# Down products of units 1 to 15 as seven products of quarters, with x held once and the result added by an accumulating DMA

**Trace summary.** How to read it: one execution, slowest core, us unless ns; L and a number is a source line. 1 busy time by engine, 2 the same in 40 slices (tenths; PEclk the granted TensorE clock), 3 DMA queues, 4 the chain that set the end, 5 groups by cost and what they waited for, 6 DMA issues and landing times.

```text
span 2242.3 us, 42271 instructions; the slowest of 8 cores (2218.0 to 2242.3 us)
## 1 busy us (share of the span) xinstructions
PE 2181.1 (97%) x12978; PEld 1250.7 (56%) x12978; DVE 1369.1 (61%) x2477; ACT 752.4 (34%) x1151; POOL 323.3 (14%) x782
## 2 busy tenths in 40 slices
PE   6999999899999999999999999999999999999997
PEld 4544344344457465665656556565665756566573
DVE  6534544634548667585766758566575766758452
ACT  3323223132233333424333343433424343332321
POOL 4222011020100202012020110203011020200100
PEclk9999999999999999999999999999999999999999
DMA  9998868878559475686848658487775847556470
GB/s 199 155 198 171 201 126 161 212 159 189 164 144 267 114 238 152 196 247 152 248 109 244 188 165 265 116 238 166 208 221 141 262 105 246 169 180 211 122 231 38
DMA packets 292762, 410.24 MB, mean 183 GB/s; under 512 B 137792, under 2 KB 141888, under 8 KB 292544
## 3 DMA queue, kind: packets, MB, share of 16 engines
q1 hardware_dynamic: 157568, 325.13, 47.5%
q0 software_dynamic: 16128, 52.44, 15.0%
q10 hardware_dynamic: 118848, 29.98, 7.2%
HBM read 378.09 MB, written 52.43 MB: 192 GB/s over the span
## 4 chain that ended last, share of the span: by engine, by line
PE 79%; DMA 6%; DVE 5%; issue 3%; ACT 2%; ACTq 1%; POOL 1%; SPq 0%; DVEq 0%; POOLq 0%
PE pf L808 23%; PE pf L704 17%; PE pf L715 13%; PE pa L704 7%; PE pa L596 7%; PE pf L688 5%; PE pf L692 5%; PE pa L661 2%; DMA scr_s<-stage 1%; DMA gu<-wgu 1%; DVE bn L901 1%; DVE bn L902 1%; PE pf L820 1%; DMA xs<-scr_gu 1%; ACTq L1302 1%
## 5 line engine op out<-in xcount | busy, mean ns | idle before, releaser
L808 PE MATMUL pf<-wd_sb,h 128*128 128x512 bf16 x2976 | 644.9, 379 | 0.0
L808 PEld LDWEIGHTS pf<-wd_sb,h 128*128 128x128 bf16 x2976 | 291.0, 98 | 348.4
L704 PE MATMUL pf<-xs,gu 128*128 128x256 bf16 x3072 | 384.3, 272 | 5.3 <-ACT y L1405 5.3
L715 PE MATMUL pf<-xT,gu 128*128 128x512 bf16 x1536 | 362.8, 379 | 1.1 <-DMA gu<-scr_gu 1.1
L704 PEld LDWEIGHTS pf<-xs,gu 128*128 128x128 bf16 x3072 | 298.6, 98 | 68.0 <-issue 19.1
L445 POOL TENSOR_SCALAR stats<-stats 128x1 f32<-128x1 f32 (+2 forms) x158 | 50.8, 321 | 1600.7 <-DVE stats L904 1583.4
L715 PEld LDWEIGHTS pf<-xT,gu 128*128 128x128 bf16 x1536 | 150.2, 98 | 158.0 <-issue 1.3
L1129 DVE TENSOR_TENSOR x<-y,x 128x1024 f32<-128x1024 f32 x64 | 78.4, 1225 | 223.5 <-ACT y L1410 223.5
L1370 ACT ACTIVATE silu<-uw 128x256 bf16<-128x256 f32 x192 | 79.8, 416 | 342.8 <-DVE uw L1043 218.7
L596 PE MATMUL pa<-xT,wqkv_sb 128*128 128x512 bf16 x736 | 171.6, 379 | 3.4 <-DMA wqkv_sb<-wqkv 2.4
L984 DVE TENSOR_TENSOR h<-silu,pf 128x512 bf16<-128x512 bf16 x96 | 65.9, 686 | 159.6 <-PE pf L692 118.7
(11 more groups left out here) (102 smaller groups left out, 2701.4 us busy)
## 6 DMA issues: line engine op xcount, KB each, us to landing
gu<-scr_s SPq DMA_DIRECT2D x672, 256.0 KB, 4.3
gu<-scr_gu SPq DMA_DIRECT2D x192, 256.0 KB, 4.2
x<-x SPq DMA_DIRECT2D x64, 512.0 KB, 6.7
out<-x SPq DMA_DIRECT2D x64, 512.0 KB, 6.1
gu<-wgu POOLq DMA_DIRECT2D x48, 512.0 KB, 11.9
wqkv_sb<-wqkv POOLq DMA_DIRECT2D x12, 512.0 KB, 10.5
gux<-wgu POOLq DMA_DIRECT2D x12, 512.0 KB, 10.0
wd_sb<-wd POOLq DMA_DIRECT2D x24, 256.0 KB, 29.6
```

Of the source, the lines that this page charges most:

```text
L704: ins = eng.matmul(bank[:, 256 * g:256 * g + 256], w[:, o:o + 128], rhs[:, c, :], start=(i < 3 and g == 0 and c == 0), stop=(c == 3), skip ...
L715: ins = eng.matmul(bank[:], w[:, 128 * kc:128 * kc + 128], half(xT3, kc), start=(kc == 0), stop=(kc == KC - 1))
L808: ins = eng.matmul(*down_step(m, kc), start=(i == 0), stop=(i == HCN - 1))
```

**Timings so far.**

| what | value |
|---|---|
| time, median of 3 runs | 2242.15 us (2241.58 to 2244.8) |
| span of the profiled execution, slowest core | 2242.3 us (cores 2218.0 to 2242.3) |
| TensorE busy | 2181.1 us, 97% |
| VectorE busy | 1369.1 us, 61% |
| ScalarE busy | 752.4 us, 34% |
| GpSimd busy | 323.3 us, 14% |
| DMA traffic | 410.24 MB, mean 183 GB/s |

**Computes.**

```python
# x: 32 x 2048 x 1024 f32; 16 heads of 64; attention within segments of 512 rows, dilation 4
x = x + layernorm(attention(layernorm(x)))      # Wq, Wk, Wv, Wo: 1024 x 1024, with biases
x = x + layernorm(ffn(layernorm(x)))
def ffn(x):                                     # int32 weights times 1/127, hidden size 3072
    gate, up = x @ w_gate.T, x @ w_up.T
    h = silu(gate) * up
    return h @ w_down.T
```

**Patch.** The down products of units 1 to 15 go by two slabs (s = 0: tiles 0 and 2; s = 1: tiles 1 and 3). A slab's down product is a 2x2 by 2x2 product of quarters (tile s or s + 2; odd or even hidden chunks; halves of the columns), computed by seven products of 12 matmuls in three banks, Q, R and X. VectorE forms sums of quarters of h for each unit (five a slab; the first slab's in batches, the earlier of them between the work of the gate and up groups), sums of quarters of w_down once, in unit 1, and combines the banks into y (five operations a slab). VectorE's addition of y to x is gone: x2 (x after the attention part) is stored to the output as soon as it is there, and the normalised y is added to it by an accumulating DMA that GpSimd issues. x is held for one unit, the rows of a later unit are loaded twice (once for the first layer norm, once for the attention's residual), and GpSimd's DMA scratch is set to 2048.

```diff
-    nc = bass.Bass("TRN2", target_bir_lowering=False)
+    nc = bass.Bass("TRN2", target_bir_lowering=False, dynamic_dma_scratch_size=2048)
...
+HP = HCN // 2
+SUBS = ((3, 2, 1, 5, 4, 7, 6), (4, 5, 1, 2, 3, 7, 6))
+BATCHES = ((slice(0, 4), slice(4, 8), slice(8, 11), slice(11, 12)),
+           (slice(0, 4), slice(4, 9, 4), slice(5, 10, 4), slice(6, 11, 4), slice(7, 12, 4)))
...
 # GpSimd
+                def fin(p, j):
+                    b, s = rows(p, j)
+                    eng.wait_ge(a_t, 4 * p + place(p, j) + 1)
+                    eng.wait_ge(d_s[j], 16 * (p + 1))
+                    eng.dma_start(out=out_d[b, s, :], in_=y_row(p, j), accum_op=ALU.add).then_inc(d_f[place(p, j)], 16)
...
 # TensorE
+                def product(p, s, n, b, first):
+                    pairs = [*range(7), 8, 9, 10, 7, 11] if p >= ST else range(HP)
+                    for i, q in enumerate(pairs):
...
+                        left, right = factors(n, s, q)
+                        ins = eng.matmul(
+                            sub_bank(p, s, b)[:], left, right, start=(first and i == 0), stop=(i == HP - 1),
+                            skip_group_check=True)
+                    ins.then_inc(t_m, 1)
...
-                    for m in range(4 if p == 0 else 0, 8):
-                        down(p, m)
+                        for m in range(4, 8):
+                            down(m)
+                    else:
+                        downs(p)
...
 # VectorE, in the groups of units 4 on
-                        if m == 0:
-                            ln4(p - 1, 3)
                         u_of(p, m)
                         w_of(p, m)
-                        if m == 0:
-                            fin(p - 1, 3)
+                        if p + 2 < units:
+                            for j in ((0, 1), (2,), (3,))[m] if m < 3 else ():
+                                ln1(p + 2, j)
+                        if m >= 4:
+                            first_sums(p, m - 4)
...
-                def fin(p, j):
-                    eng.wait_ge(a_t, 4 * p + j + 1)
-                    eng.tensor_tensor(xrow(p, j), y[:, D * (j % 2):D * (j % 2) + D], xrow(p, j), ALU.add).then_inc(v_o, 1)
...
+                def h_sum(s, n, pairs):
...
+                    eng.tensor_tensor(dst, h_part(x0, s, pairs), h_part(x1, s, pairs), op).then_inc(v_e, 1)
...
+                def comb_c11(p, s):
+                    eng.wait_ge(t_m, product_no(p, s, 7))
+                    eng.wait_ge(*y_free(p, s))
+                    eng.wait_ge(v_d, comb_no(p, s, 3))
...
+                    eng.tensor_tensor(y_row(p, s)[:, 0:512], x0, x1, op).then_inc(v_d, 1)
...
 # ScalarE
+                def c12_evict(p, s):
+                    eng.wait_ge(t_m, product_no(p, s, 5 if s == 0 else 3))
...
+                    eng.wait_ge(*y_free(p, s))
+                    eng.activation(
+                        y_row(p, s)[:, 512:1024], sub_bank(p, s, "Q" if s == 0 else "R")[:], AF.Copy).then_inc(a_y, 1)
```

More of the change, by code:

```diff
@@ L78, in build_nc @@
         h = E(nc.sbuf_tensor("h", [128, HCN * 512], BF16))
-        x = [E(nc.sbuf_tensor(f"x{i}", [128, 4 * D], F32)) for i in range(2)]
+        x0 = E(nc.sbuf_tensor("x0", [128, 4 * D], F32))
         xT1 = E(nc.sbuf_tensor("xT1", [128, KC * 512], BF16))
@@ L121, in sem @@
             return E(nc.semaphore("s_" + name))
-        d_x = [[sem(f"dx{s}{j}") for j in range(4)] for s in range(3)]
-        d_o = [sem(f"do{s}") for s in range(3)]
+        d_x = [[sem(f"dx{s}{j}") for j in range(4)] for s in range(2)]
+        d_s = [sem(f"ds{j}") for j in range(4)]
+        d_f = [sem(f"df{i}") for i in range(4)]
         d_q = [sem(f"dq{i}") for i in range(3)]
@@ L139, in build_nc @@
         d_bo = sem("dbo")
-        d_t = [sem(f"dt{j}") for j in range(4)]
+        d_t1 = [sem(f"dt1{j}") for j in range(4)]
+        d_t3 = [sem(f"dt3{j}") for j in range(4)]
         t_q = sem("tq")
@@ L259, in xrow, with x_here, x_sem, x1_slot @@
         def xrow(u, j):
-            return x[u % 3][:, D * j:D * j + D]
+            return (x1 if u == 1 else x0)[:, D * j:D * j + D]
+        def x_here(u, again=False):
+            if u == 1:
+                return 1
+            if again and u >= 2:
+                return 2 * u if u + 1 < units else 2 * u - 1
+            return {0: 1, 2: 2}.get(u, 2 * u - 3)
+        def x_sem(u, j):
+            return d_x[int(u == 1)][j]
+        def x1_slot(u, j):
+            return xh_slot(3 if u > 2 else j)
         def rows(u, j):
@@ L306, in xh_slot, with place, y_row, y_free @@
             return xh[:, D * j:D * j + D]
+        def place(p, j):
+            return (0, 2, 1, 3)[j] if p else j
+        def y_row(p, j):
+            o = D * ((0, 1, 1, 0)[j] if p else j % 2)
+            return y[:, o:o + D]
+        def y_free(p, j):
+            if p == 0:
+                return (d_f[j - 2], 16) if j >= 2 else None
+            if j in (1, 3):
+                return d_f[1 if j == 1 else 0], 16 * (p + 1)
+            return d_f[(3 if j == 0 else 2) if p > 1 else (2 if j == 0 else 3)], 16 * p
@@ new lines, in y_no, with batches, h_sum_no, h_part @@
+        def y_no(p, i):
+            return 8 + 4 * (p - 1) + i
+        def batches(p):
+            return BATCHES[p >= ST]
+        def h_sum_no(p, s, b, n):
+            before_p = sum(5 * len(batches(u)) + 5 for u in range(1, p))
+            return before_p + 5 * (len(batches(p)) if s else b) + H_SUMS[s].index(n) + 1
+        def h_part(k, s, pairs):
+            o = {11: 0, 21: 256, 12: 0, 22: 256}[k] + 128 * s
+            v = h[:].rearrange("p (q c t) -> p q c t", c=2, t=512)
+            return v[:, pairs, 1 if k in (11, 21) else 0, o:o + 128]
@@ L388, in _ @@
                     keep_gu(k)
[L389 to L393, removed]
+                eng.wait_ge(t_gu, HCN)
+                for j in range(4):
+                    store_x2(0, j)
+                for j in range(4 if units > 2 else 0):
+                    after_x2(0, j)
+                    load_x(2, j)
+                for j in range(4 if units > 1 else 0):
+                    store_x2(1, j)
+                for j in range(4 if units > 3 else 0):
+                    after_x1(2, j)
+                    load_x(3, j)
                 for p in range(units):
@@ L407, in _ @@
                                     keep_sums(m)
[L408 to L412, removed]
+                        if k == 2 and 2 <= a < units:
+                            for j in range(4):
+                                store_x2(a, j)
+                            for j in range(4 if a + 1 < units else 0):
+                                after_x2(a, j)
+                                load_x(min(a + 2, units - 1), j)
+                        again = (15, 17, 19, 21) if a >= ST else (17, 18, 19, 20)
+                        if k in again and a and a + 2 < units:
+                            after_x1(a + 2, again.index(k))
+                            load_x(a + 1, again.index(k))
+                for i in range(4):
+                    eng.wait_ge(d_f[i], 16 * units)
             @block.gpsimd
@@ L532, in _ @@
                     reload = a % 4 == 3 and a + 1 < units
+                    if p >= ST and p + 2 < units:
+                        l1(p + 2, 0, 2)
+                        l1(p + 2, 2, 2)
                     if p >= ST and more:
@@ L557, in _ @@
                         load_wo((a + 1) // 4)
[L558 to L561, removed]
-                            l1(p + 2, 2, 2)
[L563 to L567, removed]
+                    if p == 0:
+                        l4(p, 0)
+                        if p + 2 < units:
+                            l1(p + 2, 0, 2)
+                        fin(p, 0)
+                        l4(p, 1)
+                        if p + 2 < units:
+                            l1(p + 2, 2, 2)
+                        fin(p, 1)
+                        l4(p, 2)
+                        fin(p, 2)
+                        l4(p, 3)
+                        fin(p, 3)
+                    else:
+                        for j in (0, 2, 1, 3):
+                            l4(p, j)
+                            fin(p, j)
                     for k in ints:
@@ L570, in _ @@
                             load_gu(HCN * a + k)
+                        if k == 11 and a + 2 < units:
+                            l1(a + 2, 0, 4)
             @block.tensor
@@ new lines, in down @@
+                def down(m):
+                    eng.wait_ge(a_y, m - 3)
+                    for kc in range(HCN):
+                        ins = eng.matmul(*down_step(m, kc), start=(kc == 0), stop=(kc == HCN - 1))
+                    ins.then_inc(t_d, 1)
+                def product(p, s, n, b, first):
+                    pairs = [*range(7), 8, 9, 10, 7, 11] if p >= ST else range(HP)
+                    for i, q in enumerate(pairs):
+                        if s == 0 and n == 3 and i == 10 and p >= ST:
```

(151 more changed lines are left out.)

314 lines of the change are left out of this document (194 added, 120 removed).

**Predicted.** TensorE was taken to bound the kernel wherever the change acts. 78 us saved, less 24 (sums), 20 (accumulating DMA) and 8 (scratch, weight sums), gives 26 us off 2242; the forecast was 2214 us, range 2172 to 2256.

**After the run.** Run time went up by 7.1%.

| what | before | after |
|---|---|---|
| time of the profiled execution | 2242.3 us (span) | 2403.5 us (span 2402.0) |
| all undisturbed executions | 2241.5 to 2244.8 us (4) | 2395.4 and 2403.5 us |
| ratio to the kernel before | 1 | 1.0715, 95% interval 1.0673 to 1.0757 |
| TensorE busy, slowest core | 2181.1 us, 97% | 2143.5 us, 89% |
| granted clock of the slowest core | 0.995 | 0.965 |

Some executions of these kernels, up to 2633 us, were disturbed by a lower clock of a die and are left out of every time and ratio here; the trace of the run with the stores and loads of x later is one of them, and is read only before that clock fell.

The account below looks back on a forecast made before the run.

Parts of the forecast that it names:

- The step that failed: Down products: the DMA has room, share 0.29, so early stores of x2 and second loads of x should mostly hide.
- The saving of 5.2 us a unit: Down products: 168 matmuls in place of 192 at 0.217 us each save 5.2 us a unit, 78 us over 15 units.
- VectorE's sums: Groups 6 and 7, VectorE nearly full: five sums of h each delay TensorE 2 us a unit, 24 us over units 4 to 15.
- The accumulating DMA: End of the down products: the unit's fourth quarter waits for an earlier tile's addition, 1.5 us a unit, about 20 us.
- the strongest way to the other side: Unit ends: accumulating DMA takes some 24 us, TensorE waits about 12 us: 2376 us, or 2286 at half; slower given 0.24.
- The 8 us allowed for the small scratch and the weight sums: Start of the kernel: weight sums of unit 1 and the smaller scratch in the first unit cost 8 us together.

**Why the prediction was wrong.**

The forecast was 2214 us, a gain of 28 us (its own sum gives 26), with a range up to 2256; measured were 2395 to 2404 us.

**The main cause.** Holding x once moves 52 DMA transposes, which turn the first layer norm's rows for the next products, out of the down products, where the DMA had a share of 0.32 (unit 9), into the gate and up stages, where the loads of weight blocks keep it at 0.83. There a transpose that took 3.1 us takes mostly 4 to 12 us, up to 21, and stops ScalarE, which works in order, and through it TensorE. Measured: the new handling of x with the old products took 2401 to 2409 us, as much as the whole change; with those transposes left out as well it took 2281 us, so 120 of the 160 us hang on them. With a slot for each normalised tile, so that ScalarE need not wait for one transpose before it writes the next tile, TensorE waited 25.5 us for weight blocks instead, and the kernel still took 2380 us or more: it is the shared DMA, not the slot. The second load of x makes it worse: without it the new handling took 2340 us. Some 40 us that these transposes do not explain stand elsewhere: 20 in the start and unit 0, 11 in the gate and up stages of units 1 to 3, 12 in the down products of units 4 to 13, less 6 gained in the rest.

The Trainium skill, "DMA: Bandwidth & Descriptors", section "Issuing engines are not separate DMA queues", says that DMAs issued from different engines run on the same 16 DMA engines and interleave. The runs agree: in the gate and up stages of units 4 to 13 a weight block from SyncE's queue landed after 5.0 us as the median while a transpose from ScalarE was under way, and after 3.9 us while none was.

**The step that failed** is the sentence that the DMA has room in the down products, a share of 0.29, so that the early stores of x2 and the second loads of x should mostly hide. It looked at the bytes that were added and at the stage with room. The gate and up stage's bytes hardly changed (22.49 MB before and 22.72 after in unit 9). What changed was their kind: 4,224 small packets of transposes, which stand in the full diff as a moved call, were not counted at all, a term of 0 us that measured 120. GB/s fell there from 246 to 230 at a higher share. Nor did the down products keep their room: their DMA share rose to 0.76 in unit 9, and the transposes left there took 5.2 us instead of 3.1.

**What the seven products brought** failed too. The prediction had 78 us saved, 24 of them lost again to VectorE's sums. Against the kernel with the new handling of x and the plain products they brought nothing: 2395 to 2404 us for 2401 to 2409. They saved 17 us in the down products of units 4 to 13 (411.4 us for 428.6), lost 23 in those of units 1 to 3 (150.1 for 127.4), and lost 8 in the gate and up stages of units 4 to 13. What they would bring with the old handling of x was not measured.

**The saving of 5.2 us a unit** was right as a count of matmuls: TensorE is busy 36.30 us in unit 9's down products where it was 41.50. The stretch became 3.1 us shorter, 38.40 for 41.50. Most of the difference is one wait of 1.89 us (11 such waits, 36.7 us, in the whole execution), and it is ScalarE's order again:

```profile
1544.69 1.24 ACT L1554 ACTIVATE xh<-x,stats 128x1024 bf16<-128x1024 f32 x1 [1.53 <-issue]
1546.06 1.25 ACTq L1574 DMA_TRANSPOSE xT<-xh  x1
1547.52 0.60 ACT L1711 ACTIVATE y<-pa 128x512 f32<-128x512 f32 x1 [1.59 <-issue]
...
1548.26 2.10 PE L941 MATMUL pa<-wx,hx 128*128 128x512 bf16 x9 [1.89 <-ACT y L1711]
```

The eviction that frees the bank for the sixth product stands behind two normalisations and two transposes' issue. Where the second issue itself is held up, the price is high: in unit 2 it took 18.86 us and TensorE stood 22.79 us.

```profile
515.48 18.86 ACTq L1574 DMA_TRANSPOSE xT<-xh  x1
534.72 0.60 ACT L1702 ACTIVATE uw<-pa 128x512 f32<-128x512 f32 x1 [19.37 <-issue]
```

With the plain products the same issue took 15.42 us in that unit, and its down products 44.6 us, against 61.9. That fits eight independent outputs in four banks leaving more slack than products that reuse three banks; it was not tried apart.

**VectorE's sums** of h, forecast to delay TensorE by 2 us a unit, are borne out where nothing else holds the stage: unit 14's gate and up stage, which has no transposes, takes 94.0 us with them and 91.7 without, in the kernel that has only the new handling of x. A sum of 256 elements took 0.28 us where 0.2 was estimated. In units 4 to 13, where the transposes hold the stage anyway, it is only 0.8 us a unit longer with the sums.

**The accumulating DMA**, forecast to cost 1.5 us a unit because y has two rows that come free only when an addition has landed (22.5 us over 15 units, put down as 20), was the wrong place to look. It landed after 6.8 us, in the forecast's range, and TensorE hardly waited for it after unit 0. It became a wait of TensorE, 1.75 and 2.79 us in one unit, when the stores of x2 and the loads of x were held back until they met it. So the strongest way to the other side, a slow accumulation at 2286 to 2376 us, named a slower time, still below the measured one, but another mechanism.

**The start.** The 8 us allowed for the small scratch and the weight sums were too few: the first gate and up matmul came 9.9 us later and unit 0 took 11.0 us longer. The weight sums did not show: unit 1's gate and up stage took 126.5 us with them and 128.4 without, in the kernel that has only the new handling of x. The small scratch alone, in the old kernel, delayed that first matmul by 9.1 us, yet changed the time by a ratio of only 1.0016 (0.9996 to 1.0036). In unit 0 an eviction waited 19.63 us for the addition behind the store of x2. How much of that reached the end was not tried by itself.

**The clock.** The granted clock fell with the waits: 0.965 over the span, 0.995 before. Unit 1's gate and up stage had 0.92 where it had 0.97 before. Right after the wait of 22.79 us in unit 2 the granted clock was 0.50, the lower of its two levels (1.2 GHz), for 3.7 us. Part of the lost time is therefore matmuls at the lower level after a wait, and most of it goes away with the waits (0.987 over the span with the transposes left out). The Trainium skill, "TensorE: Matmul & The Clock Gate", section "What's actually happening", says that the throttled clock is the default and activity releases it; the direction of that reading agrees.

**What to carry to other kernels.**

When a buffer is given up to make room, list every transfer that changes its place, not only those that are added, and read the DMA share of the stage that it moves to. Here a transpose that took 3.1 us in a quiet stage took 7.3 us as the median and up to 21 beside a stream of weights, and when an engine that works in order waits for it, all that stands behind it waits too. A product with fewer matmuls that reuses fewer banks may also lose slack that hid such waits; unit 2's down products, 61.9 us against 44.6, point to it.

**What the runs showed of the hardware.**

- A DMA transpose of 128x1024 bf16 landed after 3.1 us with little else under way (median before, and unit 14 after) and after 5.9 us as the median of the kernel after, with single ones at 21.0 and 25.6 us.
- Issuing a transpose, 1.23 us as a rule, took up to 18.86 us while the transpose before it had not landed, and ScalarE did nothing else meanwhile. That is not the rule: of 43 issues beside an unlanded transpose in the kernel after, five took over 3 us.
- An accumulating DMA of 512 KB from GpSimd landed after 6.8 us, near the 6.1 us of a plain store from SyncE in the kernel before, and after 11.1 us beside four loads of x (median of 2).
- Nearly the same bytes went slower, and kept the DMA busier, with transposes among them: 230 GB/s at a share of 0.86, against 246 at 0.83 before the change and 234 at 0.79 with those transposes left out of the new handling of x (gate and up stage of unit 9).
